# Delta stage: two groups' inverses side by side, gram matrices in quarters, scratch laid out by group

### What is the reference?

```python
q, k, v = dwconv_silu(x @ Wq), dwconv_silu(x @ Wk), dwconv_silu(x @ Wv)   # 4 heads of 32
q, k = q / norm(q), k / norm(k);  beta = sigmoid(x @ Wb)
def step(S, chunk):                       # chunks of the sequence, in order
    Kb, Vb = K * beta, V * beta
    A = I + tril(Kb @ K.T, -1)
    T = inverse(A)
    mid = T @ Vb - (T @ Kb) @ S.T
    O = Q @ S.T + tril(Q @ K.T) @ mid
    return S + mid.T @ K, O
```

### What was edited?

- Scratch in DRAM is laid out by group, so that a group's load is one run of 4 KB per partition (8 KB for kq), and the stores of `project_pass` and the loads of o in `finish_pass` become runs of 512 bytes. `kr`, k in rows, is a new scratch tensor: `project_pass` keeps it and stores it, and `delta_pass` loads it straight into `ak`, in place of VectorE's transpose of k. A tile is stored by five DMAs in place of three.
- ScalarE copies Kb K' from PSUM to `lt` without a mask (`copy_gram`), with the order of its columns changed; VectorE takes only the masked Q K' half, and its transpose of `lt` has plain rows on both sides.
- There are two each of `lower`, `tinv` and `solve_prod`, and four each of `kq_in` and `ak`. To make room for them the weights of the first block are released before `project_pass`.
- No column is split. While group g is scanned, group g + 1 does its columns 11 to 30 and group g + 2 its columns 0 to 10: nine of g + 1 alone in the first two chunks, then eleven pairs, in which the two groups' multiplies and subtracts alternate. The gram of g + 2 is done in quarters, at the four half chunks of the first two chunks. In the scan of group 6 only g + 1 is left, its twenty columns alone; in the last nothing. Tables give the places (k counts residue h0, residue h1, update h0, update h1 of each chunk).
- Before the first scan group 0 is inverted whole, and group 1 up to column 10.
- All groups are written out; there is no loop.

```diff
+def tile_of(ap, t, u):
+    half = slice(GROUPS // 2 * u, GROUPS // 2 * u + GROUPS // 2)
+    return ap[half, :, bass.ds(t // 2 * GROUP, GROUP)].rearrange("g p t -> p g t")
+def by_group(ap):
+    return ap.rearrange("p (g t) -> p g t", t=GROUP)
...
+            kq=scratch("kq_scratch", [GROUPS, P, 2, BATCH * GROUP]),
+            k=scratch("k_scratch", [GROUPS, P, BATCH * GROUP]),
+            kr=scratch("k_rows_scratch", [GROUPS, P, BATCH * GROUP]),
+            v=scratch("v_scratch", [GROUPS, P, BATCH * GROUP]),
+            o=scratch("o_scratch", [GROUPS, P, BATCH * GROUP]),
             gate=scratch("gate_scratch", [EXPERTS, TOKENS]),
+        )
...
-                    cols = bass.ds(TILE * t, TILE)
-                    sp.dma_start(kept["v"][:, cols], v_out[u][:, :]).then_inc(stored[u], 16)
-                    sp.dma_start(kept["k"][:, cols], k_out[u][:, :]).then_inc(stored[u], 16)
-                    sp.dma_start(kept["kq"][:, :, cols], kq_out[u][:, :, :]).then_inc(stored[u], 16)
+                    sp.dma_start(tile_of(kept["v"], t, u), by_group(v_out[u][:, :])).then_inc(stored[u], 16)
+                    sp.dma_start(tile_of(kept["k"], t, u), by_group(k_out[u][:, :])).then_inc(stored[u], 16)
+                    sp.dma_start(tile_of(kept["kr"], t, u), by_group(k_rows[u][:, :])).then_inc(stored[u], 16)
+                    for a in range(2):
+                        sp.dma_start(tile_of(kept["kq"][:, :, a, :], t, u), by_group(kq_out[u][:, a, :]))\
+                          .then_inc(stored[u], 16)
...
+        kq_in = [sb(f"kq_in{i}", [P, 2, NCH, CH]) for i in range(4)]
-        lt = sb("lt", [P, NCH, CH])
-        lower = sb("lower", [P, CH, CH])
-        tinv = sb("tinv", [P, CH, CH])
-        prod = sb("solve_prod", [P, 2, CH, CH])
+        lt = sb("lt", [P, CH, NCH])
+        lower = [sb(f"lower{i}", [P, CH, CH]) for i in range(2)]
+        tinv = [sb(f"tinv{i}", [P, CH, CH]) for i in range(2)]
+        prod = [sb(f"solve_prod{i}", [P, CH, CH]) for i in range(2)]
+        ak = [sb(f"ak{i}", [P, 2, NCH, CH]) for i in range(4)]
...
-        GRAM_PLACES = {0: (0, 1, 2, 3)}
...
+        QUARTERS = 4
+        HALF = 11
+        SOLVE = 2 * (CH - 1)
+        ALONE_AT = {1: 3, 2: 1, 5: 3, 6: 1, 7: 1}
+        TAKE_AT = {1: 0, 3: 1, 5: 2, 7: 3}
+        PAIRS_AT = {9: 4, 10: 1, 11: 1, 13: 4, 14: 1}
+        LAST_AT = {k: (3, 1, 1)[k % 4 - 1] for k in range(16) if k % 4}
+        GRAM_PLACES = {0: (0,), 1: (1,), 2: (2,), 3: (3,)}
...
-            for s in range(4):
-                step(s, s % 2, True, s > 0)
-            with eng.Fori(2, GROUPS // 2) as i:
-                for u in range(2):
-                    step(2 * i + u, u, True, True)
-            step(GROUPS, 0, False, True)
...
-                        wait_free(sp, k_turned, g, 1)
-                        wait_free(sp, read_s, g, STEPS)
-                        wait_free(sp, rt_ready, g, STEPS)
...
+                def load_k(g):
+                    if g >= 2:
+                        sp.wait_ge(grammed, QUARTERS * (g - 1))
+                    sp.dma_start(k_in[g % 2][:, :, :].rearrange(whole), kept["k"][g, :, :])\
+                      .then_inc(k_loaded[g % 2], 16)
+                    if g >= 4:
+                        sp.wait_ge(read_s, STEPS * (g - 3))
+                    sp.dma_start(kq_in[g % 4][:, :, :, :].rearrange("p a n t -> p a (n t)"), kept["kq"][g, :, :, :])\
+                      .then_inc(k_loaded[g % 2], 16)
+                    if g >= 4:
+                        sp.wait_ge(out_done, STEPS * (g - 3))
+                    sp.dma_start(ak[g % 4][:, 1, :, :].rearrange(whole), kept["kr"][g, :, :])\
+                      .then_inc(k_loaded[g % 2], 16)
+                def load_v(g):
+                    if g >= 2:
+                        sp.wait_ge(rt_ready, STEPS * (g - 1))
+                    sp.dma_start(v_in[g % 2][:, :, :].rearrange(whole), kept["v"][g, :, :])\
+                      .then_inc(v_loaded[g % 2], 16)
+                load_k(0)
+                load_k(1)
+                load_v(0)
+                load_k(2)
+                for g in range(GROUPS):
+                    if g + 1 < GROUPS:
+                        load_v(g + 1)
+                    if g + 3 < GROUPS:
+                        load_k(g + 3)
...
-                        wait_landed(pe, loaded, g, u, 64)
+                        pe.wait_ge(k_loaded[g % 2], 48 * (g // 2 + 1))
-                        if not (isinstance(g, int) and g == 0 and quarter < 2):
-                            wait_before_product(pe, passed, gram_taken, 8 * g + 2 * quarter - 2)
+                        n = QUARTERS * g + quarter
+                        if n >= 2:
+                            wait_before_product(pe, passed, gram_taken, n - 1)
...
+                    def while_waiting(place):
+                        if g + 2 < GROUPS and place in GRAM_PLACES:
+                            gram(g + 2, GRAM_PLACES[place])
...
+                gram(0, range(QUARTERS))
+                gram(1, range(QUARTERS))
+                for g in range(GROUPS):
+                    scan(g)
...
+                def scan(g):
+                    if g >= 2:
+                        act.wait_ge(o_stored[g % 2], 16 * (g // 2))
+                    if g + 2 < GROUPS:
+                        set_eye(g + 2)
...
+                    for quarter in quarters:
+                        act.wait_ge(grammed, QUARTERS * g + quarter + 1)
+                        act.activation(lt[:, :, 8 * quarter:8 * quarter + 8].rearrange("p c n -> p n c"),
+                                       ps_g[quarter % 2][:, :, 0, :], ACT.Copy).then_inc(lt_copied, 1)
+                        if g + 2 < GROUPS and 2 * c in GRAM_PLACES:
+                            copy_gram(g + 2, GRAM_PLACES[2 * c])
+                        if g + 2 < GROUPS and 2 * c + 1 in GRAM_PLACES:
+                            copy_gram(g + 2, GRAM_PLACES[2 * c + 1])
...
-                        dve.wait_ge(grammed, 4 * s + quarter + 1)
-                        part = slice(8 * quarter, 8 * quarter + 8)
-                        for a, dst in ((0, lt[:, part, :]), (1, ak[u][:, 0, part, :])):
-                            dve.tensor_tensor(dst, ps_g[quarter % 2][:, :, a, :],
-                                              w["upper"][:, a, :].unsqueeze(1).to_broadcast([P, 8, CH]), ALU.mult)\
-                               .then_inc(gram_taken, 1)
-                def turn_gram(s, u):
-                    dve.transpose(ak[u][:, 1, :, :].rearrange("p n d -> p (n d)"),
-                                  k_in[u][:, :, :].rearrange("p n c -> p (n c)")).then_inc(k_turned, 1)
...
-                    dve.transpose(lower[:, :, :], lt[:, :, :].rearrange("p n c -> p c n")).then_inc(l_turned, 1)
...
-                            dve.wait_ge(solve, before - len(pieces(j - 1)) + 1)
-                        for a, b in parts:
-                            dve.tensor_tensor(area(a, b), lower[:, a:b, j:j + 1].to_broadcast([P, b - a, m]),
...
+                def take_gram(g, quarter):
+                    part = slice(8 * quarter, 8 * quarter + 8)
+                    dve.wait_ge(lt_copied, QUARTERS * g + quarter + 1)
+                    dve.tensor_tensor(ak[g % 4][:, 0, part, :], ps_g[quarter % 2][:, :, 1, :],
+                                      w["upper"][:, 1, :].unsqueeze(1).to_broadcast([P, 8, CH]), ALU.mult)\
+                       .then_inc(gram_taken, 1)
+                def turn_gram(g):
+                    dve.wait_ge(lt_copied, QUARTERS * (g + 1))
+                    dve.transpose(lower[g % 2][:, :, :].rearrange("p c i -> p (c i)"),
+                                  lt[:, :, :].rearrange("p c n -> p (c n)")).then_inc(l_turned, 1)
+                def eliminate(*columns):
+                    for g, j in columns:
+                        multiply(g, j)
+                    for g, j in columns:
+                        subtract(g, j)
...
+                def scan(g):
+                    late, soon = g + 1, g + 2
+                    alone = iter(range(HALF, CH - 1))
+                    beside = iter(range(HALF))
+                    for k in range(4 * CG):
+                        if k % 4 < 2:
+                            residue(g, k // 4, k % 2)
+                        else:
+                            update(g, k // 4, k % 2)
+                        if soon < GROUPS:
+                            for _ in range(ALONE_AT.get(k, 0)):
+                                eliminate((late, next(alone)))
+                            if k in TAKE_AT:
+                                take_gram(soon, TAKE_AT[k])
+                                if TAKE_AT[k] == QUARTERS - 1:
+                                    turn_gram(soon)
+                            for _ in range(PAIRS_AT.get(k, 0)):
+                                eliminate((late, next(alone)), (soon, next(beside)))
+                        elif late < GROUPS:
```

(20 more changed lines are left out.)

245 lines of the change are left out of this document (92 added, 153 removed).

### What did one profiled run look like?

One profiled execution on the slowest core, in us unless ns is written; L12 is line 12 of the kernel. 1 busy time (PEld: TensorE's weight loads), 2 busy tenths in 40 slices (PEclk: granted clock), 3 DMA queues, 4 the chain that ended last, 5 costly groups with the idle time before them and its releaser, 6 DMA issues. The chain is left out here.

```text
span 1714.5 us, 37022 instructions
## 1 busy us (share of the span) xinstructions
PE 1358.6 (79%) x13031; PEld 999.9 (58%) x13031; DVE 1302.5 (76%) x3207; ACT 785.6 (46%) x1400; POOL 145.2 (8%) x71
## 2 busy tenths in 40 slices
PE   0669999999999999999958888236666667577876
PEld 0556776666666666666646666135555556466665
DVE  6785127777777777777759999478889896699997
ACT  0564326656656666666545565101111111466663
POOL 2000000000000000000004434300000000122221
PEclk9879998999999999999989999655655565788897
DMA  8000003333333333333302222322222210111111
GB/s 222 1 0 0 6 7 113 113 115 113 112 111 111 114 113 112 113 113 114 111 19 93 92 108 106 128 63 65 65 65 65 66 53 16 57 55 54 49 56 37
DMA packets 118682, 133.89 MB, mean 78 GB/s; under 512 B 8256, under 2 KB 70048, under 8 KB 118560
## 3 DMA queue, kind: packets, MB, share of 16 engines
q1 hardware_dynamic: 107952, 126.42, 24.3%
q10 hardware_dynamic: 10608, 5.79, 1.2%
HBM read 102.30 MB, written 29.88 MB: 77 GB/s over the span
## 5 line engine op out<-in xcount | busy, mean ns | idle before, releaser
L899 ACT ACTIVATE glu_a<-moe_a,b1s 128x512 f32<-128x512 f32 x256 | 176.2, 688 | 228.0 <-PE moe_a L828 228.0
L845 PE MATMUL moe_y<-glu_a,w2s 128*128 128x512 f32 x512 | 261.3, 592 | 0.3 <-DVE glu_a L946 0.2
L929 DVE TENSOR_SCALAR b_raw<-b_raw 128x512 f32<-128x512 f32 x256 | 109.4, 427 | 146.9 <-ACT b_raw L904 146.6
L826 PE MATMUL moe_a<-x_hi,w_hi 128*128 128x512 f32 x256 | 192.7, 753 | 5.4 <-DVE w_lo L955 5.4
L904 ACT ACTIVATE b_raw<-moe_b,b1s 128x512 f32<-128x512 f32 x256 | 176.0, 687 | 2.7 <-PE moe_b L828 1.2
L946 DVE TENSOR_TENSOR glu_a<-glu_a,gate_row 128x512 f32<-128x512 f32 x256 | 175.7, 686 | 0.0
L938 DVE SCALAR_TENSOR_TENSOR glu_a<-glu_a,b_raw 128x512 f32<-128x512 f32 x256 | 175.6, 686 | 0.1
L845 PEld LDWEIGHTS moe_y<-glu_a,w2s 128*128 128x128 f32 x512 | 96.3, 188 | 23.9 <-DVE glu_a L946 2.0
L1456 PE MATMUL dl_g<-kq_in,k_in 32*32 32x64 f32 x2048 | 50.1, 270 | 67.0 <-DMA v_in<-v_scratch 32.7
L828 PE MATMUL moe_b<-x_hi,w_lo 128*128 128x512 f32 x256 | 102.1, 399 | 0.0
L828 PE MATMUL moe_a<-x_hi,w_lo 128*128 128x512 f32 x256 | 101.9, 398 | 0.0
(11 more groups left out here) (247 smaller groups left out, 2877.1 us busy)
## 6 DMA issues: line engine op xcount, KB each, us to landing
gate_row<-gate_scratch SPq DMA_DIRECT2D x256, 256.0 KB, 3.1
kq_scratch<-kq_out SPq DMA_DIRECT2D x16, 512.0 KB, 3.2
kq_in<-kq_scratch SPq DMA_DIRECT2D x16, 512.0 KB, 5.0
acc<-in_L_attn_inputs SPq DMA_DIRECT2D x8, 512.0 KB, 9.7
xq_scratch<-qT SPq DMA_DIRECT2D x16, 256.0 KB, 2.0
v_scratch<-v_out SPq DMA_DIRECT2D x16, 256.0 KB, 2.0
k_scratch<-k_out SPq DMA_DIRECT2D x16, 256.0 KB, 2.3
k_in<-k_scratch SPq DMA_DIRECT2D x8, 512.0 KB, 7.6
```

Source lines behind the costliest of these rows:

```text
L826: pe.matmul(bank[:, :], w1_hi[:, e, s, :], hi, start=True, stop=False)
L845: pe.matmul(bank, w["w2"][:, e, :], glu_a[e % 4][:, :], start=(e == 0), stop=(e == E - 1), skip_group_check=True).then_inc(down, 1)
L899: act.activation(glu_a[e % 4][:, :], ps_a[u][:, :], ACT.Gelu_apprx_sigmoid, bias=w["b1"][:, 0, e:e + 1]).then_inc(a_glu, 1)
L929: dve.tensor_scalar(b_raw[u][:, :], b_raw[u][:, :], 1.0 + LIMIT, 1.0 - LIMIT, ALU.min, ALU.max).then_inc(b_cut, 1)
```

### How fast was the old version?

| | us |
|---|---|
| median of 3 runs (lowest, highest) | 1717.3 (1714.5, 1717.3) |
| profiled execution, its time | 1716.2 |
| profiled execution, its span | 1714.5 |
| delta stage in the span | 1105.7 to 1462.4 |

### What did the forecast say?

VectorE sets the pace before; after, TensorE bounds the gram chunks and VectorE the others. From 1716.2 us: -27.3 (six scans), -10.4 (scan 6), +7.4 (before the first scan), +1.4 (around) make 1687.3, say 1688; range 1655 to 1713.

### Faster or slower?

The edit saved 1.4% of the run time.

The changed kernel runs in 1691.65 us (median of four runs, 1691.38 to 1697.55) against 1717.15 (1714.54 to 1717.33): a ratio of 0.9863, 95% interval 0.9840 to 0.9887, or 25.5 us less. The prediction said 1688, with 1655 to 1713 as its range.

A forecast was written before the change was run, and what follows sets the result against it.

The forecast's parts named there:

- The bound changed hands: Full scans: TensorE's own sum of 33.4 us stands above VectorE's floor, which falls from 37.0 to 30.8.
- The gram chunks: First two chunks of a full scan: TensorE's work plus pauses, 19.3 us, the middle of 22.7 and 15.9.
- Rival C: Scans: the clock stays at 1.2 GHz through the spread-out gram, 39.8 us a scan, 1709 us in all; 15%.
- The last chunks: Chunks two and three of a full scan, without gram: VectorE sets them, 15.9 us.
- Rival B: Scans: TensorE's pauses prove short in straight code and VectorE bounds everything, 31.3 us a scan, 1653 us; 20%.
- Rival D: Start of scans: loads run into the gram chunk and lengthen TensorE's pause by 4.3 us, 1737 us; 7%.
- VectorE's price: VectorE's inversion: beyond its columns, an instruction costs 0.085 us where a neighbour covers the wait, 0.21 where none does.
- Rival E: VectorE's inversion: the pairs do not cover, 5.3 us more per scan, scan 38.5, 1704.5 us in all; 5%.
- that rule: VectorE's inversion: only the number of operations counts, 15.4 us instead of 17.7; 4.5 off scan 6, 2.7 off the preparation.
- Preparation: Before the first scan: first residue at 1158.3 for 1150.95, +7.4 us, between +5 and +10.
- Scan 7: Last scan of the delta stage: nothing moved, 0 us.
- its shorter o loads: Finish stage: o loads in short runs, 0 to +1 us, against a final o store in long runs, 0 to -1: 0.

The follow-up runs named there:

- the evenly spread kernel: The changed kernel with a gram quarter in each of the four chunks and 15 pairs of columns spread over all chunks: 1691.18 us, ratio 0.9844.
- The second profile: Profile from running the changed kernel once more, with nothing changed: median 1693.57 us, ratio 0.9853.

### Why was the prediction right, and where it was not?

**The bound changed hands, as predicted.** The forecast put TensorE last in the chunks with gram work and VectorE last in the others. Nine columns taken off VectorE in the first saved nothing, and 12 bare instructions in chunk 2 cost their full 1.5 us.

**Its size was nearly right, its working was not.** The gram chunks were to take 19.3 us as the middle of 22.7 at the lower and 15.9 at the upper clock, with five pauses of 0.9 on top of the work. They took 19.3 to 19.5 in scans 3 to 5 of the first profile and 18.8 to 20.9 in those of the second, 20.4 and 20.2 on average over all six, and the clock had no part: 0.85, 0.76 and 0.58 granted, with 19.37, 19.20 and 19.21 us (the last with half the gram columns). The granted clock of these chunks was 0.65 to 0.86, where the prediction looked for 0.55 to 0.75. Work and pauses do not add; a pause is what is left of 3.87 us per 128 records when TensorE has done them sooner. The right term is 5 x 3.87 = 19.35, and 1 us more on average for stops behind loads. The step that failed is taking a mean pause from the earlier trace rows and adding it to busy time; that the middle between two clocks came to the same 19.3 was luck. Rival C falls with it as a mechanism, not only as a size. The last chunks came out at 16.7 for 15.9.

**The total, too, was helped by luck.** The terms were added to a profiled execution and come to -28.9 us; between the profiled spans the change was -18.7. The medians, -25.5, lie nearer the forecast mostly because the profiled execution of the changed kernel was the longest of four.

**Rival B** lost on the trace's reading of the pauses: they did not vanish in straight code, 7.7 us a scan. The Trainium skill (Runtime: NRT & Kernel Launch, Instruction fetch mechanics) calls the crossing of a 16 KiB block mostly hidden and says the next block comes in while one runs. The block and its 256 instructions agree with the packets of 16,384 bytes and 128 records with their weight loads; the hiding does not hold in this kernel, where the records of a block are done in 2.3 to 3.8 us (worked out from the earlier trace rows) and the next ones take 3.87 to come.

**Rival D's mechanism was there, at a smaller price.** Loads do hold TensorE up: the four sets that the scans issue make one stop each, of 2.4, 3.3, 2.9 and 3.4 us, instead of 4.3 more than usual. Two of the four fall in the chunk with gram work, the other two in the last chunk before it. Without loads the evenly spread kernel had a scan of 32.5 us for 36.7, so it is 4 us a scan there.

**VectorE's price** of 0.085 and 0.21 us an instruction held: VectorE's busy time in a full scan fell from 35.4 to 29.5 us, 5.9 for the 6.2 predicted, and chunk 2 confirms 0.125 for the cover. Rival E falls. The Trainium skill (VectorE: DVE Perf Modes, The DRAIN you can't avoid) says that semaphores between chained operations cost nothing. In chunk 2 the same instructions with the same semaphores took 1.5 us more when twelve of them waited for the one just ahead. The prediction's own estimate of what that rule would take off doesn't follow from its price: 40 and 32 bare instructions by 0.125 are 5.0 and 4.0 us, not 4.5 and 2.7; the forecast's sum is not touched by it.

**The smaller terms.** Preparation: +8.9 for +7.4. Long runs brought the first 2 MB 2.4 to 2.6 us sooner, which I had put at nothing, and a stop of 3.45 us at 1132.10, while loads ran, took it back: group 1's `lower` transpose starts at 1136.0, not 1133.5. Scan 7 was "nothing moved, 0" and cost +3.7. Its stops for instructions are 1.1 + 0.8 + 0.5 + 2.2 + 1.4 = 6.0 us, 0.8 + 0.2 + 1.3 + 0.8 = 3.1 before. Six packets start in it in either kernel, but behind four of its five stops the next one starts only 1.9 to 2.4 us later, where before it was 1.2 to 1.3 behind each of the four, and no loads run. The second profile has the same numbers. Code removed ahead of a stretch shifts where its blocks begin, so blocks may now end at worse places of the chain between the engines; that was not tested, and neither was the rest of 0.8 us. The last stage's +2.2 is not its shorter o loads: with the old layout it lasts 254.3 us as well, and it varies by more than that from variant to variant. The 0.9 us off the store of o are the long runs: 4.0 with the old layout, 3.1 with the new.

### What carries over to other kernels?

Divide TensorE's records by 128 and multiply by the block time of the trace (here 3.87 us, and never under 3.7 over two chunks): where matmuls are this small, stretches last no less, and neither the granted clock nor narrower tiles changed that here; count instructions, not columns. Large loads issued at once hold up the next block, so give them out early and in pieces when TensorE is last; here that was worth 12 us. When busy time and pauses of an engine are added, ask first whether the pause would shrink if the work grew.

### What did the runs show of the hardware?

- TensorE's instructions come in packets of 16,384 bytes, one for 128 matmul records. By their start times in the trace, two of them never start less than 3.2 us apart in this stage, in the changed kernel and in every variant. With quiet queues: the stop ends, mostly 1.0 to 1.6 us later the next packet starts (31 of 39 cases in the changed kernel's first profile, the rest later), it lasts mostly 0.9 to 1.3, and 1.1 to 1.6 us behind its end a stop ends.
- While loads run the next packet starts later, 3.6 to 4.6 us behind a stop in four of six cases of the changed kernel's first profile. Stops lasted 2.4 to 5.2 us behind 1 to 2.5 MB given out at once, and at most 2.4 with pieces of 256 KB.
- The same columns of gram work in twice the matmuls: +45 us in 1694. Half the columns in as many: no change (1693.1 for 1691.7 and 1693.6).
- On VectorE an instruction that follows the one it depends on starts its successor 0.11 to 0.125 us later than one that doesn't.
- 2 MB loaded in runs of 4 KB took 7.4 us from issue to first use, in runs of 512 bytes 10.0.
